# Splitting the last chunk of a streamed matrix product eight to four, with its second part passed on by ScalarE

**Profile.** The page is one execution under the profiler, slowest core; times in us unless marked ns, Lnnn a source line. Parts: engine busy times, 40 slices in busy tenths (PEclk is TensorE's granted clock), DMA queues, the critical chain, the costliest instruction groups (busy, mean ns, idle before and its releaser), DMA issues.

```text
span 514.2 us, 7577 instructions
## 1 busy us (share of the span) xinstructions
PE 334.1 (65%) x3133; PEld 314.6 (61%) x3133; DVE 419.8 (82%) x584; ACT 8.5 (2%) x12; POOL 23.0 (4%) x44
## 2 busy tenths in 40 slices
PE   1268757577665668756577664677656578665687
PEld 0258746467664657746467664677655567565686
DVE  8989878789787888878799787888878798788876
ACT  1000000000000000000000000000000000000005
POOL 1000000000000000000000000000000000030000
PEclk9997878888787887878888787888787887797899
DMA  9999999999999999999999999999999999999994
GB/s 242 231 252 214 220 239 227 234 216 243 219 231 233 217 252 224 220 240 224 238 214 228 232 234 228 218 235 225 238 228 217 256 218 226 236 213 214 209 211 90
DMA packets 7974, 115.49 MB, mean 225 GB/s; under 512 B 1024, under 2 KB 1184, under 8 KB 3744
## 3 DMA queue, kind: packets, MB, share of 16 engines
q0 software_dynamic: 5520, 102.40, 92.9%
q1 hardware_dynamic: 2448, 13.02, 6.5%
HBM read 217.81 MB, written 0.00 MB: 424 GB/s over the span
## 4 chain that ended last, share of the span: by engine, by line
PE 56%; another core or an unknown queue 26%; DMA 16%; DVE 1%; issue 1%; POOL 0%; POOLq 0%
PE acc L439 56%; DMA x_all<-x_main 16%; DVE xv L374 0%; DVE top_bits L321 0%; DVE y_sb L382 0%; DVE xv L380 0%; POOL x_all L242 0%; POOL x_all L244 0%; DVE row_wide L394 0%; DVE wide_count L401 0%; POOLq L545 0%
## 5 line engine op out<-in xcount | busy, mean ns | idle before, releaser
L439 PE MATMUL acc<-w_bf,x_all 128*128 128x198 bf16 x3072 | 327.3, 278 | 166.4 <-DMA x_all<-x_main 163.5
L439 PEld LDWEIGHTS acc<-w_bf,x_all 128*128 128x128 bf16 x3072 | 309.3, 110 | 185.1 <-issue 128.6
L321 DVE TENSOR_TENSOR top_bits<-top_bits,x_all 128x2048 uint16<-128x2048 uint16 x192 | 235.2, 1225 | 84.2 <-DMA x_all<-x_main 78.5
L242 POOL DMA_DIRECT2D x_all<-x_main x31 | 18.3, 594 | 418.5 <-PE acc L439 417.7
L297 DVE TENSOR_REDUCE v_sum<-v_sq 128x12 f32<-128x768 f32 (+1 forms) x33 | 30.9, 935 | 0.0
L304 DVE TENSOR_TENSOR w_bf<-v_rest,w_bf 128x768 bf16<-128x768 f32 x32 | 30.7, 959 | 0.0
L295 DVE TENSOR_TENSOR v_rest<-v_in,w_bf 128x768 f32<-128x768 f32 x30 | 28.5, 951 | 0.0
L293 DVE TENSOR_TENSOR v_sq<-v_in 128x768 f32<-128x768 f32 x30 | 28.5, 950 | 0.0
L299 DVE CAST w_bf<-v_rest 128x768 bf16<-128x768 f32 x32 | 17.8, 555 | 0.0
L292 DVE CAST w_bf<-v_in 128x768 bf16<-128x768 f32 x30 | 16.6, 553 | 0.0
L266 ACT ACTIVATE squares_off<-x_tail 128x2048 bf16<-128x2048 bf16 (+2 forms) x5 | 6.6, 1313 | 493.0 <-DMA x_tail<-x_lead 492.3
(11 more groups left out here) (43 smaller groups left out, 24.5 us busy)
## 6 DMA issues: line engine op xcount, KB each, us to landing
x_all<-x_main POOLq DMA_DIRECT2D x31, 3072.0 KB, 51.2
v_in<-v_groups SPq DMA_DIRECT2D x15, 780.0 KB, 20.1
x_all<-x_main POOLq DMA_DIRECT2D x2, 1536.0 KB, 42.6
v_first<-v_start SPq DMA_DIRECT2D x1, 1007.5 KB, 4.9
x_tail<-x_lead POOLq DMA_DIRECT2D x1, 512.0 KB, 47.8
x_tail<-x_mid POOLq DMA_DIRECT2D x1, 512.0 KB, 49.7
x_tail<-x_mid POOLq DMA_DIRECT2D x2, 256.0 KB, 50.7
x_tail<-x_end POOLq DMA_DIRECT2D x2, 80.0 KB, 50.3
```

Of the source, the lines that this page charges most:

```text
L242: pool.dma_start(x_bf[s][:, :], x_main[c, :, :]).then_inc(x_landed[s], 16)
L321: nc.vector.tensor_tensor(top_bits[:, :], top_bits[:, :], x_sub(s % SLOTS, k).bitcast(U16), ALU.max).then_inc(x_checked, 1)
L439: mm = nc.tensor.matmul(block_of(q), x[:, n * P:(n + 1) * P], w, start=False, stop=False, skip_group_check=True)
```

**Old kernel.**

| what | before |
|---|---|
| time, median of 3 | 515.88 us |
| the profiled execution: its time, its span | 516.04 us, 514.2 us |
| TensorE matmul busy | 334.1 us, 65% |
| VectorE busy | 419.8 us, 82% |
| transfers of x (q0), share of 16 engines | 92.9% |
| mean granted clock of TensorE | 0.849 |
| last matmul of the tail ends | 510.40 us |
| store of y issued | 512.39 us |
| VectorE, one flag operation of 128x1 | 0.15 us |
| VectorE, one check of 80x512 | 0.42 us |

**Computes.**

```python
# x: (1024, 50000) int32, values 0 or 1; V: (50000, 64) f32; bias: (50000, 1) f32; g_bias: scalar
xf = x.astype(V.dtype)
xv = xf @ V
sum_sq = jnp.sum(xv * xv, axis=-1)
sq_sum = xf @ jnp.sum(V * V, axis=-1)
second_order = 0.5 * (sum_sq - sq_sum)
linear = g_bias + xf @ bias
return linear + second_order[:, None]
```

**Modification.** The last chunk's first part has eight tiles and its second four. TensorE no longer waits for VectorE's check in the middle of a chunk but for a semaphore that ScalarE raises by 31 at the start and once more behind a tiny operation that waits for the last part. Half of piece 1 goes from ScalarE's sums to VectorE's checks, in two operations of 512 columns. The flags of the sums of squares are made by VectorE, between the sums of the last two banks and the last part of y, instead of by GpSimd.

```diff
-PART_SUBS = SUBS // 2
-PART_WORDS = X_WORDS // 2
+PART_SUBS = 4
+PART_WORDS = PART_SUBS * CHUNK * BATCH
...
-SQUARED = [0, 1, 3, 4, 5]
-CHECKED = 2
+SQUARED = [(0, 0, LEAD * BATCH), (1, MID * BANK // 2, MID * BANK // 2), (3, 0, MID // 2 * BANK),
+           (4, 0, MID // 2 * BANK), (5, 0, BANK)]
+CHECKED = [(1, 0, MID * BANK // 2), (2, 0, BANK)]
...
-            pool.wait_ge(piece_squared, len(SQUARED))
-            nc.gpsimd.tensor_scalar(row_wide[:, 1:], square_sums[:, :], SQUARE_256, None, ALU.is_ge).then_inc(sums_flagged, 1)
...
-            nc.scalar.activation(act_warm[:, :], ones[:, :], ACT.Square)
-            for i, of in enumerate(SQUARED):
-                sum_squares(i, of)
+            nc.scalar.activation(act_warm[:, :], ones[:, :], ACT.Square).then_inc(second_part_in, CHUNKS - 1)
+            act.wait_ge(last_part_landed, 16)
+            act.wait_ge(second_part_in, CHUNKS - 1)
+            nc.scalar.activation(act_warm[:, :], ones[:, :], ACT.Square).then_inc(second_part_in, 1)
+            for i, (of, first, n) in enumerate(SQUARED):
+                sum_squares(i, of, first, n)
...
-            dve.wait_ge(piece_landed[CHECKED], 16)
-            narrow(piece_bf(CHECKED), LAST_ROWS).then_inc(top_step, 1)
-            dve.wait_ge(top_step, 3)
+            steps = 2
+            for of, first, n in CHECKED:
+                dve.wait_ge(piece_landed[of], 16)
+                for at in range(first, first + n, BANK):
+                    narrow(piece_bf(of)[:, at:at + BANK], PIECES[of][2]).then_inc(top_step, 1)
+                    steps += 1
+                    dve.wait_ge(top_step, steps)
...
             sum_parts(2)
             sum_parts(3)
+            dve.wait_ge(piece_squared, len(SQUARED))
+            nc.vector.tensor_scalar(row_wide[:, 1:], square_sums[:, :], SQUARE_256, None, ALU.is_ge).then_inc(sums_flagged, 1)
             finish_y(1)
...
                         if k == PART_SUBS:
-
-                            pe.wait_ge(x_checked, (body * SLOTS + s) * SUBS + k + 2)
+                            pe.wait_ge(second_part_in, body * SLOTS + s + 1)
```

More of the change, by code:

```diff
@@ L133, in fm_kernel @@
         last_part_landed = sem("last_part_landed")
+        second_part_in = sem("second_part_in")
         v_landed = [sem(f"v_landed{s}") for s in range(V_SLOTS)]
@@ L254, in _, with sum_squares @@
                 pool.dma_start(piece_bf(i), src).then_inc(piece_landed[i], 16)
-            pool.wait_ge(piece_squared, len(SQUARED))
-            nc.gpsimd.tensor_scalar(row_wide[:, 1:], square_sums[:, :], SQUARE_256, None, ALU.is_ge).then_inc(sums_flagged, 1)
         @block.scalar
         def _(act):
-            def sum_squares(i, of):
-                rows, n = PIECES[of][2], PIECES[of][1] * PIECES[of][4]
+            def sum_squares(i, of, first, n):
+                rows = PIECES[of][2]
                 act.wait_ge(piece_landed[of], 16)
@@ L265, in sum_squares @@
                     act.wait_ge(piece_squared, i)
-                nc.scalar.activation(squares_off[0:rows, 0:n], piece_bf(of), ACT.Square,
+                nc.scalar.activation(squares_off[0:rows, 0:n], piece_bf(of)[:, first:first + n], ACT.Square,
                                      accum_out=square_sums[0:rows, i:i + 1]).then_inc(piece_squared, 1)
             act.wait_ge(constants_set, CONSTANTS)
-            nc.scalar.activation(act_warm[:, :], ones[:, :], ACT.Square)
-            for i, of in enumerate(SQUARED):
-                sum_squares(i, of)
+            nc.scalar.activation(act_warm[:, :], ones[:, :], ACT.Square).then_inc(second_part_in, CHUNKS - 1)
[4 more added lines that the diff above has]
+                sum_squares(i, of, first, n)
             act.wait_ge(flag_ready, 1)
@@ L392, in _ @@
             sum_parts(1)
-            dve.wait_ge(top_step, 4)
+            dve.wait_ge(top_step, steps + 1)
             nc.vector.tensor_scalar(row_wide[:, 0:1], top_of_row[:, :], float(BF16_256), None,
```

**Estimate beforehand.** Transfers of x were taken to set the pace up to the last chunk's end, then TensorE's matmuls and the sums. Sums 1.6 us earlier less 0.15 gave 1.45 us gain, taken as 1.2: 514.7 us, 514.1 to 515.7 in 8 of 10 cases.

**After the run.** The kernel needs nearly the same time, 0.31% less.

With the change the kernel takes 514.55 us (median of 11 runs, 514.35 to 515.29), before it 515.94 us (median of 11). The ratio is 0.9969, with a 95% interval of 0.9959 to 0.9979: faster by 0.3%. The times with the change fall into two groups: seven of 514.35 to 514.62 us and four of 515.15 to 515.29 us. The profiled execution is one of the second group: 515.15 us, with a span of 513.4 us. Of the eleven times before, three are at 517.38 to 517.56 us, some 1.5 us above the other eight; none with the change is, and no trace of such an execution is kept.

The account below looks back on a forecast made before the run.

Parts of the forecast that it names:

- the split and the passing on: Last chunk and tail: from 495.3 us TensorE does 130 matmuls in 11.4 us, until 506.7 instead of 508.5.
- half of piece 1: Tail: VectorE's own work, with two checks more of 0.42 us, ends near 506.9 us.
- the end through TensorE: Last chunk to tail: first part lands near 495.2 us, second before its turn; the sums start 1.6 us earlier.
- the chunk before the last becomes part of the chain: Behind that chunk TensorE has no slack, and its time varies with the granted clock: about 9.5 us, or 11.21.
- the length of that chunk and what it leaves: Chunk before the last: a middling 10.1 us leaves about 1.1 us gain; 11.2 us leaves a tenth.
- the end follows the store of y: Kernel's end: gain counted only along last transfers, TensorE's matmuls, sums and flag, 1.45 us; GpSimd's last operation was not read.
- moving the flags only costs: Tail: VectorE's flag operation, now ahead of the last sums, gives back about 0.15 us.

Follow-up runs that it names:

- the old tail: Kernel before with the last chunk split eight to four and TensorE waiting for ScalarE's tiny operation; sums and flags as before: 516.00 us, ratio 0.9998.
- the split alone: Kernel before with only the last chunk split eight to four; TensorE still waits for VectorE's check: 515.96 us, ratio 0.9999.
- the passing on alone: Kernel before, two parts of six tiles, with TensorE waiting for ScalarE's tiny operation instead of VectorE's check: 515.91 us, ratio 0.9995.

**Why the prediction came out right, and which step of it failed.**

The time forecast was 514.7 us, with a range of 514.1 to 515.7; 514.55 us was measured. The number was right, the mechanism only half, and that the two met is in part luck.

**The main cause of the outcome.** The kernel before had two ends at the same time, and the change moves both. One goes through TensorE, the sums and the store of y: store at 512.39 us, span 1.8 us behind it, 514.2. The other goes through ScalarE's last sum of squares and GpSimd's flag operation, at 510.38 us, with the span 3.8 us behind it, 514.2 too. With the split and the passing on alone, and the flags still on GpSimd, the store of y was issued 1.44 us earlier, and the kernel took 516.00 us, no less than before. With the flags alone moved to VectorE it took 515.89 us, no less either. With both moves it took 514.89 us, and with half of piece 1 taken from ScalarE as well, 514.55 us. The traces show the two ends directly. In the kernel before, the last control instruction of SyncE, which issues the store, is over at 513.97 us and GpSimd's, a drain of 3.56 us that begins with its operation, at 513.88. With the split and the passing on, SyncE's moves to 512.57 us and GpSimd's stays at 513.85, and the span with it, at 514.1. With the flags moved too, GpSimd is done at 509.92 us, and the span ends behind SyncE's 512.92, at 513.1. So the gain of 1.4 us is no sum of the parts' gains: each alone is worth nothing that can be measured.

**Right: the end through TensorE.** The prediction put the landing of the last chunk's first part, now of eight tiles, near 495.2 us (it was 495.21), said that the second part would be there before its turn, and that ScalarE's operation on it would delay nothing. By the trace of before it expected the sums to begin near 506.9 where that trace has 508.55; they begin at 507.68 in the profiled execution, at 507.09 in the one with an early GpSimd operation added, which is of the lower group of times, at 506.89 where the gap ahead of the chunk before the last was filled with work, and at 506.72 with the old tail.

**Right: the chunk before the last becomes part of the chain, and its clock decides.** The prediction said that TensorE would have no slack behind that chunk, whose length varies with the granted clock. In the profiled execution after, the granted clock was 0.74 in the last 2.5 us of the gap ahead of the chunk and 0.50, its lower level of 1.2 GHz, from 485.6 to 489.5 us, and the chunk took 10.7 us. In the kernel before it was 0.98 and then 0.59 in the same two stretches, and the chunk took 9.8. With 16 matmuls on zeros in the gap ahead of it the clock stood at 1.00, the chunk took 8.35 us, and none of nine times was in the group around 515.2 us that had four of the change's eleven. With the early GpSimd operation one of seven was, at 515.28 us; the profiled one of those, at 514.73 us, had the chunk at 9.8 us. All four upper times of the change have a mean granted clock of 0.845, the seven lower ones 0.845 to 0.850. So the two groups fit two lengths of this chunk; that nothing else parts them is not shown. The Trainium skill, "TensorE: Matmul & The Clock Gate", in its part on the clock gate, says that the clock is cut to half when TensorE has been little busy, and that the same kernel can have more or fewer slow matmuls from one execution to the next. The traces agree with the first (0.50 behind 4.80 us of idle, 1.00 behind 1.05 us), and the two groups of times fit the second, though only one execution of the upper group has a trace here. The length of the idle time does not settle it alone: with the gaps filled, a chunk behind 7.87 us of idle took 9.71 us, and in the kernel before one behind 5.41 us took 11.21.

**Off by a little: the length of that chunk and what it leaves.** The prediction took it as about 9.5 us, done near 495.2 or before. Its own rows give 9.8 us (144 matmuls in 13.98, less 4.2 for the last 48), so done near 495.4, 0.2 us behind the landing. By its own terms a chunk of 10.1 us leaves 1.3 us of gain, where it has 1.1, and one of 11.2 us leaves 0.2, where it has a tenth. These slips are small beside the range.

**Wrong: that the end follows the store of y, and that moving the flags only costs.** This is the step that failed. The prediction followed the chain of waits, which ends at the store of y, and booked the move of the flags as a loss of 0.15 us. It is what lets the rest count: with the whole change and the flags back on GpSimd the kernel took 515.52 us, 1 us more. The cost that had been booked is not to be seen: from the first sum to the store are 3.84 us before (508.55 to 512.39), 3.84 after (507.68 to 511.52), and 3.84 with the flags alone moved (508.50 to 512.34). By the prediction's own reasoning the split and the passing on without the new tail would have been at least as fast as the whole; they gained nothing. That the forecast time was met is luck in this: the operation that held the other end was moved by the same change, though nobody had seen that it held anything.

**Not credited: half of piece 1.** The prediction saw in it only two more checks for VectorE. It lets ScalarE's last sum be ready 0.45 us earlier (509.83 instead of 510.28). With the flags on VectorE, which without it waits 0.29 us for that sum ahead of the last part of y, the medians are 0.34 us apart (514.89 us without it, 514.55 with it), though their intervals overlap. With the flags on GpSimd they are 0.48 us apart (516.00 and 515.52), and there no time of the one is among those of the other.

**Not told apart: the split and the passing on.** The prediction took the passing on and the split as one step. Each by itself already makes the store 1.1 to 1.2 us earlier (511.23 with the split alone, 511.29 with the passing on alone); together they make 1.44. The split leaves TensorE 66 matmuls behind its wait instead of 82, and the passing on starts those 82 at 500.25 us instead of 501.34. Neither was timed by itself with the flags moved, so whether both are needed stays open. An estimate from these traces is that the second of them is worth about 0.2 us: the store is issued at 511.04 us with the whole change in an execution of the lower group, and at 511.23 with the split alone.

**What to carry to other kernels.**

Before a gain at the end of a kernel is forecast, list the last instruction of every engine and its distance to the end of the span, not only the chain that the profile follows: an engine outside the chain, whose last operation is done nearly 2 us before the store is issued, can still set the end. Where two ends coincide, each edit tested alone reads as worthless, so test them in pairs before one is thrown away. And an engine that has become the bound takes its clock with it: look for spread between executions, and see whether idle time ahead of its last burst is the cause.

**What the runs showed of the hardware that had not been expected.**

- A small late operation of GpSimd (128x5, 0.24 us in the profile) is followed by the end of the span only 3.7 to 3.8 us behind its start, in five kernels in which it starts between 509.86 and 510.38 us. What fills that time is a drain, a control instruction of GpSimd that takes 3.56 us in all five; the other engines' drains at the end take 0.01 to 0.07 us. Where the store of y is the end, the span is 1.8 to 1.9 us behind its issue. The same form of operation on GpSimd 56 us before the end costs nothing (514.60 us beside 514.55): there the drain is over at 509.98 us, 2.7 us ahead of SyncE's. Why a drain behind a late operation takes 3.56 us, and whether the 52 us or more without an operation ahead of it have a part in that, stays open. The Trainium skill, "Runtime: NRT & Kernel Launch", in its breakdown of what comes before and after a kernel, has a barrier at the end that waits until all engines are done. The traces agree that the end waits for all, though they do not tell whether at that barrier: with the split and the passing on and the flags on GpSimd, the drains of the four other engines are over by 512.57 us and GpSimd's at 513.85, and the last semaphore instructions of the four stand at 514.02 to 514.03.
- With 16 matmuls of 512 columns more ahead of three chunks of four, the mean granted clock rose from 0.845 to 0.903 (profiled executions), and the kernel was not slower for it (514.58 us beside 514.55). In that execution chunks behind 1.05 to 1.49 us of idle took 8.35 to 8.37 us, one behind 2.78 us took 10.00.
